# Mamba prefix: the convolution as taps on a projection by ScalarE and VectorE, and the exponent banks handed over in pairs

## What was changed

The second, third and fourth convolution are now done as the first was: TensorE multiplies W_in with 515 columns of x, ScalarE scales a shifted view of the product by the first tap, and VectorE adds the three other taps, one instruction each, in place. Both halves of a chunk use the same two banks in turn. The SiLU reads SBUF and not PSUM. `w_conv`, its eight GpSimd products and the load of the broadcast taps are gone. The exponential is taken in two instructions of two banks each, and TensorE refills a pair when that pair has been read, not when all four have. GpSimd's odd units wait for the first pair only.

```diff
-AT_CONV = ((0, 0, 1, 1, 2, 2, 3, 3), (0, 0, 1, 1, 2, 2, 3, 3), (1, 1, 2, 2, 3, 3, 4, 4))
+AT_PROJECT = ((0, 2), (0, 2), (1, 3))
...
-        fir_bank = [wide(kd_banks, 0), wide(kd_banks, 2)]
+        def fir_bank(c, half):
+            return wide(kd_banks, 2 * half if c == 0 else 0)
+
+        def moved(c, half, tap):
+            first = tap if c == SEG else HALO - tap
+            return fir_bank(c, half)[:, first:first + T]
...
-                sp.dma_start(taps_bc[:, at, :], taps[:, at, :].broadcast_to([P, P, NTAP])).then_inc(taps_loaded[half], 16)
...
-            def conv(c, half, taps):
...
-                for tap in taps:
-                    if c == SEG:
-                        moving = seg_t[:, tap:tap + T]
-                    else:
-                        first = OFF[c] + HALO - tap
-                        moving = pre_t[:, first:first + T]
-                    last = mm(k_bank[half], w_conv[:, tap, half * P:(half + 1) * P], moving,
-                              start=tap == 0, stop=tap == NTAP - 1)
...
+            def project(c, half):
+
+                if c == 1 and half == 0:
+                    pe.wait_ge(pre_loaded, 16)
+                if c == SEG and half == 0:
+                    pe.wait_ge(z_kept, NH)
+                elif c > 0 and half == 0:
                     pe.wait_ge(dt_ready, NH * c)
-                    pe.wait_ge(lag_ready, NH * min(c, N_PRE))
-                    pe.wait_ge(b_sides_ready, min(c, N_PRE))
...
+                    pe.wait_ge(lag_ready, NH * c)
+                    pe.wait_ge(b_sides_ready, c)
+                if c > 0 and half == 1:
+                    pe.wait_ge(fir[0], NTAP * (c + 1))
+                bank = fir_bank(c, half)
+                x, first = (seg_t, 0) if c == SEG else (pre_t, OFF[c])
+                by = w_in[:, half * P:(half + 1) * P]
+                mm(bank[:, 0:T], by, x[:, first:first + T], start=True, stop=True)
+                mm(bank[:, T:T + HALO], by, x[:, first + T:first + T + HALO], start=True, stop=True).then_inc(projected, 1)
...
-                pe.wait_ge(w_ready, n)
                 for q in range(NQ):
+                    if n > 0 and q % 2 == 0:
+                        pe.wait_ge(w_ready, 2 * (n - 1) + q // 2 + 1)
                     at = slice(q * QP, (q + 1) * QP)
                     last = mm(row_banks[:, q], lag[at, half, tile * P:(tile + 1) * P],
                               a_diag[at, half].rearrange("p s c -> p (s c)"), start=True, stop=True)
-                last.then_inc(exponents_done, 1)
+                    if q % 2 == 1:
+                        last.then_inc(exponents_done, 1)
...
-                    for step in range(NH * NTAP):
-                        if AT_CONV[c][step] == j: conv(c + 1, step // NTAP, range(step % NTAP, step % NTAP + 1))
+                    if j == AT_PROJECT[c][0]: project(c + 1, 0)
+                    if j == AT_PROJECT[c][1]: project(c + 1, 1)
...
-            def first_tap(half):
+            def first_tap(c, half):
                 act.wait_ge(loaded, 16)
-                act.wait_ge(projected, half + 1)
-                fn(xc[:, half, tokens(0)], fir_bank[half][:, HALO:HALO + T], ACT.Identity,
+                act.wait_ge(projected, NH * c + half + 1)
+                fn(xc[:, half, tokens(c)], moved(c, half, 0), ACT.Identity,
                    scale=fir_taps[:, half, 0:1]).then_inc(fir[half], 1)
...
-                act.wait_ge(conv_done[half], c)
-                fn(xc[:, half, tokens(c)], k_bank[half], ACT.Silu, bias=conv_bias[:, half:half + 1]).then_inc(xc_ready, 1)
...
-                act.wait_ge(exponents_done, n + 1)
                 if n >= N_RING:
                     act.wait_ge(summed_up, n - N_RING + 1)
-                two = weight[:, 2 * (n % N_RING):2 * (n % N_RING) + 2]
-                fn(two.rearrange("p n t -> p (n t)"), row_banks[:, :, :].rearrange("p b t -> p (b t)"),
-                   ACT.Exp).then_inc(w_ready, 1)
+                for two in range(2):
+                    act.wait_ge(exponents_done, 2 * n + two + 1)
+                    fn(weight[:, 2 * (n % N_RING) + two], row_banks[:, 2 * two:2 * two + 2].rearrange("p b t -> p (b t)"),
+                       ACT.Exp).then_inc(w_ready, 1)
...
+                if j == AT_PROJECT[c][0]: first_tap(c + 1, 0)
+                if j == AT_PROJECT[c][1]: first_tap(c + 1, 1)
...
+            def later_taps(c, half):
+
+                x = xc[:, half, tokens(c)]
+                for tap in range(1, NTAP):
+                    vec.wait_ge(fir[half], NTAP * c + tap)
+                    V.scalar_tensor_tensor(x, moved(c, half, tap), fir_taps[:, half, tap:tap + 1], x,
+                                           ALU.mult, ALU.add).then_inc(fir[half], 1)
...
-                vec.wait_ge(w_ready, n + 1)
+                vec.wait_ge(w_ready, 2 * n + 2)
...
+                if j == AT_PROJECT[c][0]: later_taps(c + 1, 0)
+                if j == AT_PROJECT[c][1]: later_taps(c + 1, 1)
...
-                pool.wait_ge(w_ready, n + 1)
+                pool.wait_ge(w_ready, 2 * n + 2 - half)
```

More of the change, by code:

```diff
@@ L126, in turn_drives, with mamba_ffn_program @@
     return sum(t < s for t in TURN_DRIVES)
-def mamba_ffn_program(nc, x_pre, x_seg, x_rows, pack, taps, w_in_d, w_out_d, w_ffn, c_stage, out):
+def mamba_ffn_program(nc, x_pre, x_seg, x_rows, pack, w_in_d, w_out_d, w_ffn, c_stage, out):
     ctx = ExitStack()
@@ L151, in mamba_ffn_program @@
         w_in = sb("w_in", [P, 2 * DI])
-        taps_bc = sb("taps_bc", [P, DI, NTAP])
-        w_conv = sb("w_conv", [P, NTAP, DI])
         a_neg = sb("a_neg", [P, NH, NS])
@@ L279, in mamba_ffn_program @@
         w_loaded = sem("w_loaded")
-        taps_loaded = [sem(f"taps_loaded{half}") for half in range(NH)]
         pre_loaded = sem("pre_loaded")
@@ L288, in mamba_ffn_program @@
         fills = sem("fills")
-        wc_ready = sem("wc_ready")
         skip_ready = sem("skip_ready")
@@ L299, in mamba_ffn_program @@
         fir = [sem(f"fir{half}") for half in range(NH)]
-        conv_done = [sem(f"conv_done{half}") for half in range(NH)]
         xc_ready = sem("xc_ready")
@@ L372, in _ @@
             sp.dma_start(pre_t[:, 0:first], x_pre[:, 0:first]).then_inc(first_loaded, 16)
-            for half in reversed(range(NH)):
-                at = slice(half * P, (half + 1) * P)
-                sp.dma_start(taps_bc[:, at, :], taps[:, at, :].broadcast_to([P, P, NTAP])).then_inc(taps_loaded[half], 16)
             sp.dma_start(w_raw[:, :], w_ffn).then_inc(ffn_loaded, 16)
@@ L400, in _ @@
             mm, turn = nc.tensor.matmul, nc.tensor.transpose
-            def conv(c, half, taps):
[L404 to L408, removed]
-                    if c == SEG:
-                        pe.wait_ge(x_loaded, 32)
-                    pe.wait_ge(dt_ready, NH * c)
-                    pe.wait_ge(lag_ready, NH * min(c, N_PRE))
-                    pe.wait_ge(b_sides_ready, min(c, N_PRE))
-                if c == SEG and taps[0] == 0:
-                    pe.wait_ge(z_kept, half + 1)
-                for tap in taps:
-                    if c == SEG:
-                        moving = seg_t[:, tap:tap + T]
-                    else:
-                        first = OFF[c] + HALO - tap
-                        moving = pre_t[:, first:first + T]
-                    last = mm(k_bank[half], w_conv[:, tap, half * P:(half + 1) * P], moving,
-                              start=tap == 0, stop=tap == NTAP - 1)
-                if taps[-1] + 1 == NTAP:
-                    last.then_inc(conv_done[half], 1)
@@ L427, in project @@
[L427 to L432, removed]
+            def project(c, half):
[4 more added lines that the diff above has]
+                elif c > 0 and half == 0:
+                    pe.wait_ge(dt_ready, NH * c)
+                    pe.wait_ge(lag_ready, NH * c)
[7 more added lines that the diff above has]
+                mm(bank[:, T:T + HALO], by, x[:, first + T:first + T + HALO], start=True, stop=True).then_inc(projected, 1)
@@ L577, in seg_row @@
                 if s == 0:
-                    pe.wait_ge(w_ready, N_UNITS)
+                    pe.wait_ge(w_ready, 2 * N_UNITS)
                 if s >= 2:
@@ L666, in _ @@
             for half in range(NH):
-                project(half)
+                project(0, half)
             stay_warm(b_bank[0], WARM_FIR)
@@ L752, in negative_a, with silu_x @@
                 nc.scalar.mul(a_neg[:, :, :], a_neg[:, :, :], -1.0).then_inc(a_done, 1)
-            def first_tap(half):
+            def first_tap(c, half):
                 act.wait_ge(loaded, 16)
-                act.wait_ge(projected, half + 1)
-                fn(xc[:, half, tokens(0)], fir_bank[half][:, HALO:HALO + T], ACT.Identity,
+                act.wait_ge(projected, NH * c + half + 1)
+                fn(xc[:, half, tokens(c)], moved(c, half, 0), ACT.Identity,
                    scale=fir_taps[:, half, 0:1]).then_inc(fir[half], 1)
-            def silu_first(half):
```

(21 more changed lines are left out.)

## The computation

```python
xz = x @ W_in
x_branch, z = jnp.split(xz, 2, axis=-1)
xc = silu(causal_depthwise_conv(x_branch, conv_w) + conv_b)      # 4 taps
ssm = xc @ W_x                                                   # B (16), C (16), dt (1)
dt = softplus(ssm[..., -1:] + dt_bias)
A = -jnp.exp(A_log)
def step(h, inp):                                                # over the tokens
    h = h * exp(dtt[:, :, None] * A) + (dtt * xt)[:, :, None] * Bt[:, None, :]
    return h, jnp.einsum('bds,bs->bd', h, Ct)
y = (ys + xc * D_param) * silu(z)
x = layernorm(x + y @ W_out)
x = layernorm(x + fp4_linear(silu(fp4_linear(x, w_gate)) * fp4_linear(x, w_up), w_down))
```

## Baseline

| what | us |
|---|---|
| time, median of 3 runs | 201.14 (200.45 to 201.65) |
| the profiled execution's own time | 201.64 |
| its span on the slowest core | 199.5 |
| cores | 197.4 to 199.5 |
| start, up to the first exponents | 0 to 23.3 |
| first chunk of the prefix | 23.3 to 52.9 |
| second chunk | 52.9 to 84.5 |
| third chunk, which also prepares the segment | 84.5 to 122 |
| segment: scans over the 16 states | 122 to 165 |
| output product, norm, feed-forward layer | 165 to 199.5 |

### Profiler output for the unedited kernel

The page is one execution under the profiler, slowest core; times in us unless marked ns, Lnnn a source line. Parts: engine busy times, 40 slices in busy tenths (PEclk is TensorE's granted clock), DMA queues, the critical chain, the costliest instruction groups (busy, mean ns, idle before and its releaser), DMA issues.

```text
span 199.5 us, 2699 instructions; the slowest of 8 cores (197.4 to 199.5 us)
## 1 busy us (share of the span) xinstructions
PE 175.5 (88%) x942; PEld 76.6 (38%) x944; DVE 135.5 (68%) x200; ACT 124.0 (62%) x171; POOL 125.7 (63%) x119
## 2 busy tenths in 40 slices
PE   7995999995799997499999676689999999898992
PEld 2442432231133241132333134355555653644571
DVE  0588445259843529974341775999999999698963
ACT  2155165979544688635559794989999980045341
POOL 3558428967995435774261664679869899182354
PEclk9998899999999999999999999999999999999999
DMA  5950000000000000000000007055553643000001
GB/s 109 319 163 0 3 0 0 0 0 3 0 0 0 0 7 2 0 0 3 0 0 0 2 21 145 0 83 76 79 126 70 106 94 53 5 2 2 0 0 53
DMA packets 4989, 7.60 MB, mean 38 GB/s; under 512 B 560, under 2 KB 2160, under 8 KB 4976
## 3 DMA queue, kind: packets, MB, share of 16 engines
q1 hardware_dynamic: 4688, 7.16, 17.1%
q10 hardware_dynamic: 288, 0.27, 0.4%
HBM read 7.14 MB, written 0.29 MB: 37 GB/s over the span
## 4 chain that ended last, share of the span: by engine, by line
PE 46%; ACT 22%; DVE 10%; issue 10%; POOL 8%; DMA 3%; POOLq 0%; DVEq 0%; ACTq 0%
PE row_banks L524 10%; PE kd_banks L422 9%; ACT u_scaled L854 8%; PE kd_banks L538 7%; ACT weight L797 7%; ACT weight L837 6%; PE row_banks L490 5%; POOL weight L1277 4%; DVE lag L1092 3%; PE kd_banks L445 3%; DMA w_in<-in_w_in 3%; POOL dt L1293 2%; PE kd_banks L490 2%; PE kd_banks L510 2%; POOL u L1244 1%
## 5 line engine op out<-in xcount | busy, mean ns | idle before, releaser
L797 ACT ACTIVATE weight<-row_banks 128x2048 f32<-128x2048 f32 x24 | 45.0, 1876 | 34.6 <-PE row_banks L524 34.5
L1277 POOL TENSOR_TENSOR weight<-weight,u_side 128x512 f32<-128x512 f32 (+1 forms) x24 | 43.7, 1820 | 36.0 <-ACT weight L797 33.7
L1055 DVE TENSOR_TENSOR weight<-weight,kd_banks 128x1536 f32<-128x1536 f32 (+1 forms) x24 | 35.5, 1485 | 30.4 <-ACT weight L797 30.3
L1293 POOL TENSOR_TENSOR dt<-lag,xc 128x512 f32<-128x512 f32 x31 | 38.7, 1275 | 9.0 <-DVE lag L1092 6.2
L524 PE MATMUL row_banks<-a_diag,lag 32*128 32x512 f32 x192 | 27.4, 639 | 6.0 <-ACT weight L797 5.9
L611 PE MATMUL kd_banks<-dt,packed 128*128 128x512 f32 x64 | 30.0, 596 | 0.1
L538 PE MATMUL kd_banks<-weight,b_sides 128*32 128x512 f32 x192 | 25.4, 604 | 1.7 <-POOL weight L1277 1.7
L837 ACT ACTIVATE weight<-dt,a_neg 128x512 f32<-128x512 f32 x32 | 21.1, 710 | 0.0
L854 ACT ACTIVATE u_scaled<-u_tokens,b_tokens 128x256 f32<-128x256 f32 x46 | 19.7, 497 | 0.7 <-PE row_banks L568 0.5
L1092 DVE TENSOR_TENSOR_SCAN lag<-weight,h,kd_banks 128x512 f32<-128x512 f32 x16 | 20.0, 1259 | 0.0
L1092 DVE TENSOR_TENSOR_SCAN lag<-weight,h,row_banks 128x512 f32<-128x512 f32 x16 | 19.4, 1254 | 0.0
(11 more groups left out here) (148 smaller groups left out, 250.1 us busy)
## 6 DMA issues: line engine op xcount, KB each, us to landing
xc<-c_stage SPq DMA_DIRECT2D x16, 256.0 KB, 4.6
gate<-in_w_ffn SPq DMA_DIRECT2D x1, 560.0 KB, 7.3
taps_bc<-in_taps SPq DMA_DIRECT2D x2, 256.0 KB, 5.9
pre_t<-in_x_pre SPq DMA_DIRECT2D x1, 512.0 KB, 8.8
pre_t<-in_x_pre SPq DMA_DIRECT2D x1, 257.5 KB, 4.9
seg_t<-in_x_seg SPq DMA_DIRECT2D x1, 257.5 KB, 8.0
x_res<-in_x_rows SPq DMA_DIRECT2D x1, 256.0 KB, 8.6
out<-out_rows SPq DMA_DIRECT2D x4, 64.0 KB, 1.5
```

Of the source, the lines that this page charges most:

```text
L797: fn(two.rearrange("p n t -> p (n t)"), row_banks[:, :, :].rearrange("p b t -> p (b t)"), ACT.Exp).then_inc(w_ready, 1)
L1055: V.tensor_tensor(w, w, by, ALU.mult).then_inc(v_weighted, 1)
L1277: G.tensor_tensor(w, w, by, ALU.mult).then_inc(p_weighted, 1)
L1293: G.tensor_tensor(prod_at(s, half), h_at(s, half), c_row_at(s), ALU.mult).then_inc(prod_ready, 1)
```

## Forecast, written ahead of the run

The prediction took TensorE's chain to bound the prefix; chunks giving 3.5, 4.5 and 6 us sum to 14 us, all on the path, so 201.1 - 14 = 187 us, range 180 to 193.

## On the chip

New time over old: 0.9735, so faster.

The kernel after takes 196.95 us (median of 4 runs) against 201.39 us for the kernel before beside it. In two of the four runs, the profiled one among them, a core was held up at a lower granted clock (the share of TensorE's full clock that it was allowed; core 4 lost about 6 us in the feed-forward layer at 0.90), so the ratio goes by the other two, 195.84 and 196.29 us, and the profile after is read on core 2 (192.7 us), the core of the profile before (199.5 us). The ratio is 0.9735 (95% interval 0.9699 to 0.9772), that is 5.3 us, or 2.65%, faster.

The account below looks back on a forecast made before the run.

Parts of the forecast that it names:

- the bound: Prefix, 24 units in three chunks: TensorE's chain of exponents, sums and convolution taps, about 4 us a unit where taps stand.
- the added work: Per chunk: ScalarE from 20.81 to about 24.5 us, VectorE from 17.99 to 22.4, GpSimd staying at 19.89.
- two half exponentials: ScalarE in each prefix unit: a half takes about 1.08 us, so a unit holds it 2.16 us instead of 1.88.
- The wait that was feared most: Prefix: VectorE's taps hold banks the next projection needs, stalling sums, ring and exponents; slower by over 0.5%: chance 0.03.
- The price put on it: About 204 us if projections stall: 0.28 us more in each of 24 exponentials, with the tap work on top.
- TensorE at 22.5 us a chunk: Middle chunk: 7.7 us of tap products out, two projections at about 1.1 us in; busy 28.05 falls to about 22.5.
- the exponent products at 1.07 us a unit: TensorE's exponents in each prefix unit, priced at 1.07 us, the first link of its chain.
- an even average with 2.5 us of stalls: Middle chunk: no engine needs over 24.5 of 31.6 us; about 2.5 us of stalls added gives 27 us.
- the last chunk at 6 us: Prefix, third chunk, the longest: forecast to give 6 us.
- The middle chunk: Prefix, second chunk: forecast at 27 us instead of 31.6, 4.5 us less than before.
- The first: Prefix, first chunk, with the quantisation on ScalarE and GpSimd: forecast to give 3.5 us.
- the start: Stretch ahead of the first exponential: the prediction lists no gain or loss there.

## Review

### Why the direction was right and the size wrong

**What was measured.** The change makes the kernel 2.65% faster, 5.3 us, where 14 us were forecast. The main cause of the gain: the convolution's sixteen matmul records a chunk, 7.8 us of TensorE, left the chain that sets the prefix, and four records of the projection, 2.1 us, took their place. With the taps alone the stretch from the first to the last exponential fell from 91.8 us (mean of the cores) to 85.8 us on the cores that kept their granted clock. The hand-over in pairs brought it to 83.1 us on top of the taps; alone it was worth only 1.8 us (90.0 us, 199.84 us in all, ratio 0.9940). It gains little alone: while the convolution stands between the exponents, TensorE finds all banks free anyway, and the steps stay at 4.0 us.

**Right: the bound, and the added work.** The forecast took TensorE for the bound of the prefix and ScalarE and VectorE for able to take the taps. In the kernel before, ScalarE stood idle for 10.7 us of the middle chunk for TensorE's exponent products, and taking work from TensorE did shorten it. VectorE's busy time in the middle chunk was forecast at 22.4 us and measured 22.10; ScalarE at 24.5 and measured 23.10, since two half exponentials follow each other in 1.94 us together and not in 2.16. The wait that was feared most, of a projection for VectorE's taps, did not come: TensorE stood idle for 0.0 us ahead of the middle chunk's projections. The price put on it, about 204 us, was not added up from its terms: 24 times 0.28 us on 201.1 give 207.8 us, with neither the taps nor what the removed convolution gives back.

**Wrong: TensorE at 22.5 us a chunk.** The forecast took the exponent products at 1.07 us a unit however they are issued. TensorE measured 26.73 us. The four products of a unit use 32 partitions each and run at the same time: eight records of about 640 ns end within 1.14 us. Cut in two pairs by a wait, each pair takes as long as the four. With the sum put between the two pairs, one pair alone took 1.13 us with no wait before it, and the kernel took 202.16 us, against 193.58 us for the same kernel without that edit. So the products' 9.1 us a chunk became 13.4. The Trainium skill, "TensorEngine Tiling (Array Packing)", section "Key Properties", says that different tiles of the array can load weights and multiply in parallel; by that rule a pair leaves half of the array idle, and the trace agrees, with 1.13 us for a pair and 1.14 us for two.

**Wrong: an even average with 2.5 us of stalls.** The forecast compared busy sums of a chunk with its length. But two of eight steps belong to ScalarE alone, before as after: the one with the two table loads and SiLU (5.77 us before, 5.90 after) and the one with exponential and logarithm of dt (3.86, then 4.30). The change could act on the other six, 22.0 us before, and brought them to 18.2. Two of these, with a projection, stay above 4 us: the second pair, sum, projection and the next unit's exponents stand in line on TensorE while ScalarE waits for the projection (2.1 us a chunk) and then for the exponents (4.1 us). ScalarE's idle time in the middle chunk was 5.4 us, where 2.5 were allowed; its work was 1.4 us less than forecast, and the chunk took 28.4 us and not 27. How much of it is the doubled exponent products is read and not measured. Against the kernel with the taps alone, where the products keep their 9.1 us, the steps that the pairs lengthen grow by 1.8 us a chunk, 1.3 of it in the two steps above 4 us. With half of each sum left out, 3 us less TensorE work shortened the chunk by 1.0 us, so much of TensorE's excess is spent while ScalarE is busy anyway. No run kept the exchange in halves and the products at their old price.

**Wrong: the last chunk at 6 us.** It gave 2.5 us from its first to its last exponential, the largest miss of any term. It had no row of its own in the sum and was given most because it was the longest. Its length beyond the others is in part a longer step, SiLU of z and of x between two table loads on ScalarE (6.71 us before, 6.84 after), and for the rest what lies between the last exponential and the segment; from the start of that exponential to the end core 2 took 83.8 us before and 83.6 after. Neither got shorter. The middle chunk gave 3.2 us where 4.5 was forecast. The first gave 2.7 us on core 2 and 3.5 us, as forecast, on core 1; the two differ in the first step of the kernel before (3.38 and 4.11 us). No run isolates the last chunk; this is read from the timelines alone.

**Missed: the start.** The forecast let the start keep its time. With the two loads of the broadcast taps gone, the large load of the feed-forward weights (560 KB) is issued at 1.16 us and no longer at 2.10 us, and the parameters, on the other queue, land after 8.2 us instead of 6.1 (core 2). The first tap needs them. With the two loads put back, read by nothing, the parameters landed after 5.8 us, the first exponential came at 23.4 us instead of 25.3, and the kernel took 193.58 us, ratio 0.9628 against 0.9735: 0.0107 of 201.4 us, 2.2 us of the missing 8.7, are this. The Trainium skill, "DMA: Bandwidth & Descriptors", section "Queues, rings and completion order", says that each DMA engine takes packets in turn from the queues it has work for; by that rule the parameters share the engines with whatever stands in the other queue. The landing times are consistent with it. Both kernels have load in the other queue at that time, and why two loads of 256 KB of broadcast taps delay the parameters less than the weights of 560 KB do was not tried.

**The sum.** On core 2: 8.4 us less between the first and last exponential, 1.75 us more before it, 0.2 us less behind it, 6.8 us in all of its span. Of the 14 us forecast, 5.6 are missing in the prefix (0.8, 1.3 and 3.5 by chunk) and 1.75 at the start. The time fell by 5.3 us and not by 6.8, as it goes by the slowest core of each execution: before, that was core 2 with 199.5 us, of cores from 197.4 us on, while in the runs of 195.84 and 196.29 us core 2 took 191.8 and 191.4 us and the slowest core 193.8 and 194.2. Why the cores lie further apart after the change is open.

### What to carry to other kernels

Before cutting a group of matmuls by a wait, look whether their records overlap (their number times the mean, 8 x 640 ns, against the time they take, 1.14 us): a part of such a group can cost as much as the whole, as half of this one did. Price a change in a loop step by step and not by the engines' sums: steps that another engine owns do not shrink, here 10 of 28 us. And when a load is removed, see which load moves up and what then lands later; a small load on the critical path can land later for it, here by 2 us.

### What the runs showed of the hardware

Two matmul products on two row tiles took as long as four on four: 1.13 us for four records, 1.14 us for eight.

With less work on TensorE, cores ran for a part of the prefix at a lower granted clock. With the taps alone TensorE was busy for 21.34 us of 29 us of the first chunk on core 1, which kept its clock; on five cores of eight the clock fell in that chunk (0.88 over the 29 us on core 4), and they took 87.3 to 88.8 us for the prefix and not 85.8. With half the sums left out, the only edit to a kernel whose cores all held 1.00 there, the clock fell on every core in the first chunk, and on cores 3 and 7 again and for longer (0.82 on core 3 in the 28 us from 76 us on); these two took 88 us instead of 83 to 84. Figures between 0.5 and 1 are means of a stretch in which the clock was for a part at the lower of its levels, 1.2 and not 2.4 GHz. In the kernel after (26.73 busy us of 28.5 in the middle chunk) all cores held 1.00 from the first to the last exponential. So the products that run two at a time may have bought something, in that TensorE stayed busy. That connection is a reading of these rows; no run was made for it.
